# A graph-attention kernel on one core: the mean for rows without edges moved from TensorE and VectorE to GpSimd

## The chip, the cores and the metric

The kernel runs on one core of one Trainium2 chip. The metric is the device time of one execution in microseconds (us), the median of several runs. An engine is named TensorE (PE; PEld is its weight load), VectorE (DVE), ScalarE (ACT), GpSimd (POOL) or SyncE (SP); each has a queue of its own that it works through in order, and waits on semaphores where it needs another's result.

## What is computed

The input is x (6144 x 128), a sparse 0/1 matrix adj (6144 x 6144, about two entries in a row), the keys and values `input` (6144 x 128) and weights. Two attention layers follow each other, both over the columns that a row of adj marks:

```python
def _L0_gnn_ref(xx_anchor, input, adj, weight):
    anchor_adj = jnp.einsum('md,de,ne->mn', xx_anchor, weight, input)
    scores = jnp.where(adj > 0, anchor_adj, NEG_PAD)
    atten = jax.nn.softmax(scores / TEMPERATURE, axis=1)
    return atten @ input
...
h = jnp.maximum(_layernorm(x, axis=-1), 0.0)
x = x + _L0_gnn_ref(h, L0_gnn_input, adj, L0_gnn_weight)
h = jnp.maximum(_layernorm(x, axis=-1), 0.0)
x = x + _L1_gnn_ref(h, L1_gnn_W, L1_gnn_a, adj, 6144)
```

A row of adj without any entry has the same score in every column, so its softmax is uniform, and the first layer's result for it is the mean of `input` over all rows. That mean is what the change is about. The second layer (a leaky-relu attention with a threshold of 0.0001 on the weights) gives such a row nothing.

## The kernel before

The 6144 rows are 48 tiles of 128, in 12 blocks of four tiles (`SIZES`, `NB = 12`, `B = 4`). The columns are three thirds (`G = 3`). A block so has 12 "edge tiles", one for each tile and third; each holds up to 128 edges, one on a partition.

Every engine runs the same loop over n, in which several blocks are in work at once, each one stage further: block n is loaded and folded, n-1 gets its lists of columns, n-2 its scores, n-3 its softmax and attention, n-4 the second layer's projection. I call one turn of that loop a stage.

SyncE loads adj in pieces of 1 MB into a ring of five. ScalarE turns a piece into signs (L848), TensorE folds the signs into keys (L1412), and VectorE reads the column numbers out of them (`find` L1004, `decode`, `list_columns`). `columns_of_edges` ends with the index lists (L1084, L1086) that POOL waits for. POOL then issues indirect DMAs, each of which brings one row per partition: `neighbours(b, first, last)` gathers the rows of `input` for the edges of block b into X (L797, 12 DMAs), and `records(g, first, last)` gathers rows of the projected table of third g, for the second layer (L805, one DMA for each tile). The last block's X lies in the arena, in the room of the load ring.

VectorE forms the score of an edge from X (`score`, L1115), the softmax (`centre`, `normalise`) and the share of each edge, `p_e` (L1172). `shares` multiplies the one-hot matrix of the edge tile, in fp8, with `p_e` to RTp (L1174, 128x1536), and TensorE's `attend` sums RTp times X over the three thirds in PSUM (L1505). `p_e` lies in a PSUM bank, SB; so do the second layer's shares (`shares_of`, in S3).

For rows without edges `rows_without_edges` (L1203) makes, for each tile, the identity times the flags `empty_all`, and `attend` adds one more matmul of that with the mean of `input`, `mean_b` (L1507), to the same sum. `add_attention` (L1210) adds the sum to x and takes the norms of the second layer. The projection of the second layer is written to the tables in DRAM (`store`), one block at a time; when the last block of a third is stored (`third_stored`), its records can be gathered.

After block 11 the second layer runs over six groups of eight tiles. `take(i)` (L1297) waits for the records of group i; L1356 forms the products with the shares and L1625 the sums.

What sets the order is each engine's code as written by hand. POOL's before the change, from the loop's last turns on:

```python
                pool.wait_ge(folded, T * G)
                third_stored(1)
                records(1, 0, 12)
                neighbours(NB - 1, 0, BG)
                records(1, 12, 5 * Q)
                records(0, FROM[NB - 1], T)
                third_stored(2)
                records(2, 0, 2 * Q)
```

## Time and profile before

| | us |
|---|---|
| median of three runs | 670.65 |
| lowest and highest | 668.12, 672.45 |
| the profiled execution | 668.12 |
| its span in the profile | 666.6 |
| VectorE busy | 490.8 (74%) |
| ScalarE busy | 407.2 (61%) |
| TensorE busy | 399.5 (60%) |
| POOL busy | 286.5 (43%) |

Busy time is an average over the run. Up to about 449 us adj is loaded and the DMA engines move some 330 to 425 GB/s; afterwards they move 50 to 130, and the engines work on what is left of the first layer and on the second. A line of the chain of waits says what released the next piece of work, so it is the place to see what an instruction is worth.

### The profile page before, as it was taken

How to read it: one execution, taken by the hardware profiler on the slowest of the kernel's cores; microseconds unless marked ns; L12 is line 12 of the kernel's file. 1: busy time of each engine (PE TensorE's matmuls, PEld its weight loads, DVE VectorE, ACT ScalarE, POOL GpSimd, SP SyncE). 2: the span in 40 equal slices, each digit the busy share in tenths (PEclk: the TensorE clock that was granted, in tenths of full speed). 3: DMA queues.
4: the chain of work that ended last, by engine and by line, in shares of the span. 5: the costliest groups of instructions: out<-in, count | busy, mean ns of one | idle time of the engine just before them, and what ended most of it. 6: DMA issues, size and time to landing. Idle time of an engine off the chain costs nothing.

```text
span 666.6 us, 9873 instructions
## 1 busy us (share of the span) xinstructions
PE 399.5 (60%) x3043; PEld 274.6 (41%) x3043; DVE 490.8 (74%) x2173; ACT 407.2 (61%) x424; POOL 286.5 (43%) x329
## 2 busy tenths in 40 slices
PE   3146174757878787777868685765561621536654
PEld 1012032435554555444636363544450521536653
DVE  0006949798989898987989896979865513679994
ACT  6247579777898989979998988974220110022232
POOL 6000042240606060605147574747777777777000
PEclk9666587979797979988989998978875655657777
DMA  8999979999999999999999999961222232234222
GB/s 330 401 425 420 418 250 392 374 354 368 361 349 402 393 403 382 406 412 378 344 408 395 401 398 410 395 252 52 69 69 56 70 101 53 54 85 132 86 80 82
DMA packets 37479, 186.78 MB, mean 280 GB/s; under 512 B 7856, under 2 KB 8112, under 8 KB 18864
## 3 DMA queue, kind: packets, MB, share of 16 engines
q1 hardware_dynamic: 28208, 167.02, 64.0%
q0 software_dynamic: 9216, 19.11, 9.6%
q8 instruction: 25, 0.41, 0.2%
q14 instruction: 30, 0.25, 0.1%
HBM read 179.73 MB, written 6.37 MB: 279 GB/s over the span
## 4 chain that ended last, share of the span: by engine, by line
DVE 47%; PE 12%; POOL 12%; issue 11%; DMA 9%; ACT 8%; DVEq 0%; SPq 0%; POOLq 0%; ACTq 0%
DMA arena<-in_adj 8%; POOL arena L805 6%; PE K L1412 4%; ACT arena L848 4%; DVE keys L1004 3%; DVE G L1115 3%; ACT R_all L877 2%; DVE RTp L1174 2%; POOL X L797 2%; POOL arena L797 2%; DVE stats L1189 1%; DVE stats L1212 1%; DVE cand L1034 1%; DVE cand L1022 1%; POOL E L805 1%
## 5 line engine op out<-in xcount | busy, mean ns | idle before, releaser
L848 ACT ACTIVATE arena<-arena,half_c 128x2048 fp8e4<-128x2048 int32 x144 | 282.0, 1998 | 41.7 <-DMA arena<-in_adj 33.4
L797 POOL DMA_INDIRECT X<-in_L_gnn_input,idx_all x132 | 125.9, 953 | 279.9 <-DVE idx_near L1086 243.0
L1412 PE MATMUL K<-arena,bits 128*128 128x512 fp8e4 x576 | 167.1, 430 | 23.2 <-ACT arena L848 23.1
L805 POOL DMA_INDIRECT arena<-table,idx_near x96 | 92.8, 967 | 29.9 <-issue 29.0
L1412 PEld LDWEIGHTS K<-arena,bits 128*128 128x128 bf16 x576 | 59.5, 108 | 94.1 <-ACT arena L848 30.5
L1004 DVE MAX8 keys<-K 128x8 int32<-128x128 f32 x192 | 42.3, 281 | 56.9 <-PE K L1412 56.8
L805 POOL DMA_INDIRECT E<-table,idx_near x48 | 45.8, 955 | 15.4 <-issue 14.3
L1410 PE MATMUL K<-key_add,key_one 128*128 128x512 bf16 x48 | 20.8, 433 | 46.0 <-ACT arena L848 23.8
L1505 PE MATMUL W<-X,RTp 128*128 128x128 f32 x240 | 37.6, 298 | 4.6 <-DVE RTp L1174 4.3
L877 ACT CAST R_all<-G 128x512 fp8e4<-128x512 f32 x36 | 19.8, 587 | 30.6 <-PE G L1446 30.6
L1424 PE MATMUL G<-g,R_all 128*128 128x128 bf16 x324 | 26.1, 232 | 18.5 <-DVE g L1137 9.6
L1505 PEld LDWEIGHTS W<-X,RTp 128*128 128x128 f32 x240 | 33.8, 212 | 8.1 <-issue 7.8
L973 ACT ACTIVATE above<-above,zero_c 128x24 f32<-128x24 f32 x6 | 1.9, 314 | 52.8 <-DVE above L1342 52.8
L1424 PEld LDWEIGHTS G<-g,R_all 128*128 128x128 fp8e4 x324 | 21.4, 104 | 28.2 <-DVE g L1137 14.5
L1492 PE MATMUL SB<-mi,R_all 128*128 128x6 bf16 x144 | 5.7, 168 | 42.3 <-DVE mi L1157 42.2
L910 ACT ACTIVATE hid<-x_all,shift,rstd 128x128 f32<-128x128 f32 x48 | 19.8, 481 | 16.8 <-DVE shift L1224 16.7
L1115 DVE SCALAR_TENSOR_TENSOR G<-G,X 128x128 f32<-128x128 f32 x99 | 26.1, 323 | 3.1 <-PE G L1424 3.0
L1410 PEld LDWEIGHTS K<-key_add,key_one 128*128 128x128 bf16 x48 | 4.8, 99 | 54.5 <-issue 27.2
L1538 PE MATMUL W<-w_sb,hid_t 128*128 128x128 f32 x96 | 24.0, 342 | 3.7 <-ACT hid_t L917 3.7
L1492 PEld LDWEIGHTS SB<-mi,R_all 128*128 128x128 fp8e4 x144 | 4.6, 101 | 47.6 <-DVE mi L1157 47.6
L1075 DVE TENSOR_TENSOR ohs_all<-slot_of,SA 128x192 bf16<-128x192 bf16 x12 | 4.2, 354 | 24.4 <-PE SA L1470 24.4
L1174 DVE TENSOR_TENSOR RTp<-RT_all,SB 128x1536 f32<-128x1536 fp8e4 x12 | 21.0, 1753 | 0.4
(253 smaller groups left out, 975.9 us busy)
## 6 DMA issues: line engine op xcount, KB each, us to landing
arena<-in_adj SPq DMA_DIRECT2D x144, 1024.0 KB, 9.9
table<-hs SPq DMA_DIRECT2D x12, 262.0 KB, 8.8
hs<-table SPq DMA_DIRECT2D x12, 262.0 KB, 2.6
E<-in_L_gnn_input SPq DMA_DIRECT2D x1, 3072.0 KB, 25.8
out_x<-x_all SPq DMA_DIRECT2D x12, 256.0 KB, 2.0
x_all<-in_x SPq DMA_DIRECT2D x1, 2560.0 KB, 19.3
X<-in_L_gnn_input,idx_all POOLq DMA_INDIRECT x132, 5.4
arena<-table,idx_near POOLq DMA_INDIRECT x96, 2.5
```

Of the source, the lines that this page charges most:

```text
L797: pool.indirect_dma_start(out=x_of(b)[:, e, :], out_offset=None, in_=inp, in_offset=bass.IndirectOffsetOnAxis(ap=idx_all[:, at:at + 1], ax ...
L805: pool.indirect_dma_start(out=E[g][:, t, :], out_offset=None, in_=tables[g], in_offset=bass.IndirectOffsetOnAxis(ap=idx_near[:, t, g:g + 1 ...
L848: nc.scalar.activation(sign[:, load % RING, :], ring[:, load % RING, :], ACT.Sign, bias=half_c[:], scale=1.0, saturate=False).then_inc(sig ...
L877: nc.scalar.copy(R_all[:, bass.ds(FROM[b] * G + i, width), :], one_hot_bank(i // 4)[:, 0:width * P].rearrange("p (e r) -> p e r", r=P), sa ...
L1004: last = nc.vector.max(keys[:, b % 2, u, q, :], K[tile % 2][:, q * w:(q + 1) * w])
L1115: last = stt(prod, prod, 1.0, x_of(b)[:, e, :], ALU.mult, ALU.mult, accum_out=s_e[:, b % 2, e:e + 1])
L1174: tt(RTp[:, 0:n_e], RT_all[:, edges(b), :], p_e[:, 0:n_e].unsqueeze(2).broadcast_to([P, n_e, P]), ALU.mult).then_inc(RTp_r, 1)
L1410: mm(bank_[:], key_one[:], key_add[:], start=True, stop=False)
L1412: last = mm(bank_[:], bits[:, third * TB + j, :], sign[:, load % RING, j * FOLD:(j + 1) * FOLD], start=False, stop=(third == G - 1 and j = ...
L1424: last = mm(spread_bank(t)[:, g * P:(g + 1) * P], R_all[:, (FROM[b] + t) * G + g, :], g3[:, c, t, :], start=(c == 0), stop=(c == PIECES - 1))
L1505: mm(att_of(b)[:, t * D:(t + 1) * D], RTp[:, e, :], x_of(b)[:, e, :], start=(g == 0), stop=False)
L1538: mm(W1[:, t * D:(t + 1) * D], hid_t[:, t, :], w_sb[:, 1, :], start=True, stop=True)
```

## The change

The mean for rows without edges no longer goes through TensorE. POOL forms `mean_w`, the mean times the flags of the block's rows (`scale_mean`), and adds it to x in place (`add_mean`); VectorE's `add_attention` waits for that addition (`mean_added`) instead of `hx_r`, for which POOL now waits. `rows_without_edges`, `no_row` and the extra matmul are gone. In POOL's queue each pair of products stands in the middle of the 12 gathers of a later block, and the last records and gathers are split anew. `p_e` becomes a tile in SBUF, and the second layer's shares stay in `w_e`, also SBUF.

```diff
-        no_row = sb("no_row", [P, B, P])
+        mean_w = sb("mean_w", [P, B, D])
...
+        p_e = sb("p_e", [P, BG])
...
-        p_e = SB[:, 288:288 + BG]
-
-        def shares_of(i):
-            return S3[i % 2][:, 256:256 + QG]
...
+                def scale_mean(b):
+
+                    if b == 0:
+                        pool.wait_ge(mean_kept, 1)
+                    pool.wait_ge(empty_r, b + 1)
+                    size = SIZES[b]
+                    link(pool.tensor_tensor(mean_w[:, 0:size], mean_b[:].unsqueeze(1).broadcast_to([P, size, D]),
+                                            empty_all[:, tiles(b)].unsqueeze(2).broadcast_to([P, size, D]), ALU.mult))
+
+                def add_mean(b):
+
+                    pool.wait_ge(hx_r, b + 1)
+                    pool.tensor_tensor(x_all[:, tiles(b), :], x_all[:, tiles(b), :], mean_w[:, 0:SIZES[b]], ALU.add
+                                       ).then_inc(mean_added, 1)
+                    pool.wait_ge(mean_added, b + 1)
...
-                    neighbours(n - 1, 0, BG)
+                    neighbours(n - 1, 0, BG // 2)
+                    if n >= 2:
+                        scale_mean(n - 2)
+                        add_mean(n - 2)
+                    neighbours(n - 1, BG // 2, BG)
...
                 pool.wait_ge(folded, T * G)
+                scale_mean(NB - 2)
+                add_mean(NB - 2)
                 third_stored(1)
-                records(1, 0, 12)
-                neighbours(NB - 1, 0, BG)
-                records(1, 12, 5 * Q)
+                records(1, 0, 2 * Q)
+                neighbours(NB - 1, 0, BG // 2)
+                scale_mean(NB - 1)
+                add_mean(NB - 1)
+                neighbours(NB - 1, BG // 2, BG)
+                records(1, 2 * Q, 5 * Q)
...
-                def rows_without_edges(b):
-
-                    wait(dve, att_r, b)
-                    for t in range(SIZES[b]):
-                        last = ts(no_row[:, t, :], ident[:], empty_all[:, FROM[b] + t:FROM[b] + t + 1], None, ALU.mult)
-                    last.then_inc(no_row_r, 1)
-
                 def add_attention(b):
 
-                    dve.wait_ge(hx_r, b + 1)
+                    dve.wait_ge(mean_added, b + 1)
...
-                    link(tt(shares_of(i), w_e, spread_shares(i)[:, :, PK - 1], ALU.mult))
+                    link(tt(w_e, w_e, spread_shares(i)[:, :, PK - 1], ALU.mult))
...
-                    w = shares_of(j // 2)[:, (j % 2) * BG:(j % 2 + 1) * BG]
+                    w = w_e[:, (j % 2) * BG:(j % 2 + 1) * BG]
...
-                    pe.wait_ge(no_row_r, b + 1)
...
-                            mm(att_of(b)[:, t * D:(t + 1) * D], RTp[:, e, :], x_of(b)[:, e, :],
-                               start=(g == 0), stop=False)
-                        last = mm(att_of(b)[:, t * D:(t + 1) * D], no_row[:, t, :], mean_b[:], start=False, stop=True)
+                            last = mm(att_of(b)[:, t * D:(t + 1) * D], RTp[:, e, :], x_of(b)[:, e, :],
+                                      start=(g == 0), stop=(g == G - 1))
```

On POOL, from block 10's gathers to the end of block 11's, before the change. X is a block's gathered rows, E and arena are the rooms for the records and for block 11's gathers, `table` is a table of the second layer:

```order
L797 DMA X<-in_L_gnn_input,idx_all 128x128 x12
L805 DMA E<-table,idx_near 128x131 x8
L805 DMA arena<-table,idx_near 128x131 x12
L797 DMA arena<-in_L_gnn_input,idx_all 128x128 x12
L805 DMA arena<-table,idx_near 128x131 x28
L805 DMA E<-table,idx_near 128x131 x4
L805 DMA arena<-table,idx_near 128x131 x56
```

And now, on the same stretch:

```order
L793 DMA X<-in_L_gnn_input,idx_all 128x128 x6
L804 TENSOR_TENSOR mean_w<-mean_b,empty_all 128x512
L810 TENSOR_TENSOR x_all<-x_all,mean_w 128x512
L793 DMA X<-in_L_gnn_input,idx_all 128x128 x6
L817 DMA E<-table,idx_near 128x131 x8
L804 TENSOR_TENSOR mean_w<-mean_b,empty_all 128x512
L810 TENSOR_TENSOR x_all<-x_all,mean_w 128x512
L817 DMA arena<-table,idx_near 128x131 x16
L793 DMA arena<-in_L_gnn_input,idx_all 128x128 x6
L804 TENSOR_TENSOR mean_w<-mean_b,empty_all 128x512
L810 TENSOR_TENSOR x_all<-x_all,mean_w 128x512
L793 DMA arena<-in_L_gnn_input,idx_all 128x128 x6
```

Block 10's gathers are split in two with the pair for block 9 between them, the pair for block 10 follows the first table's records, 16 records in place of 12 stand ahead of block 11's gathers, and those are split around the pair for block 11.

On VectorE, at the end of a stage of the repeated part, before (mie and d_e belong to the shares of block n-2, the rest to the next stage's `decode`):

```order
L1156 CAST mi<-mi_w 128x4x2
L1157 TENSOR_TENSOR mi<-mi_w,mi 128x4x2
L1004 MAX keys<-K 128x8 x4
L1203 TENSOR_SCALAR no_row<-ident,empty_all 128x128 x4
L1163 TENSOR_REDUCE mie<-SB 128x24
L1166 TENSOR_TENSOR d_e<-s_e,mie 128x12
L45 ISA
L1013 CAST code_f<-keys 128x128
L1015 TENSOR_TENSOR over_key<-over_key,keys 128x16
...
L1025 TENSOR_TENSOR over_rest<-over_rest,code_f 128x128
L1172 TENSOR_TENSOR SB<-x_e,mie 128x12
L1174 TENSOR_TENSOR RTp<-RT_all,SB 128x1536
```

And now:

```order
L1177 CAST mi<-mi_w 128x4x2
L1178 TENSOR_TENSOR mi<-mi_w,mi 128x4x2
L1025 MAX keys<-K 128x8 x4
L1184 TENSOR_REDUCE mie<-SB 128x24
L1187 TENSOR_TENSOR d_e<-s_e,mie 128x12
L45 ISA
L1034 CAST code_f<-keys 128x128
L1036 TENSOR_TENSOR over_key<-over_key,keys 128x16
...
L1046 TENSOR_TENSOR over_rest<-over_rest,code_f 128x128
L1193 TENSOR_TENSOR p_e<-x_e,mie 128x12
L1195 TENSOR_TENSOR RTp<-RT_all,p_e 128x1536
```

The four products between the last MAX and the sums of `mie` are gone, and the share `p_e` is written to a tile of its own.

## Rows read from the trace of the kernel before

**Rows 1.** The page, part 4: shares of the chain that ended last, by engine.
```profile
DVE 47%; PE 12%; POOL 12%; issue 11%; DMA 9%; ACT 8%; DVEq 0%; SPq 0%; POOLq 0%; ACTq 0%
```

**Rows 2.** Busy us by stretch: PE, PEld, DVE, ACT, POOL, clock, DMA share, GB/s.
```profile
199.71:234.20 34.49, 26.50 (x207) 17.75 (x206) 31.08 (x151) 31.70 (x33) 11.47 (x13) 0.90 1.01 399
268.68:305.31 36.63, 27.38 (x207) 17.45 (x206) 31.19 (x150) 32.03 (x33) 11.47 (x13) 0.91 1.02 408
374.45:412.19 37.74, 25.55 (x207) 16.89 (x206) 30.76 (x150) 32.08 (x33) 23.06 (x25) 0.95 1.02 402
412.19:449.14 36.95, 26.94 (x205) 17.00 (x204) 31.13 (x150) 31.63 (x32) 22.50 (x24) 0.91 0.88 342
```

**Rows 3.** The chain of waits, 199 to 235: start, us, engine, tile, line.
```profile
207.56 0.77 DVE no_row L1203 x4
...
212.76 1.75 DVE RTp L1174
...
223.69 1.51 DVE G L1115 x12
```

**Rows 4.** Waits of the whole run: engine, tile, line, waited for, us, times, longest.
```profile
POOL X L797 <- DVE idx_near L1086: 243.0, 11, 78.3
...
DVE G L1115 <- DMA arena<-in_L_gnn_input,idx_all: 7.9, 1, 7.9
```

**Rows 5.** POOL in order of time, 449 to 585: start and duration.
```profile
449.14 0.95 POOL L797 DMA_INDIRECT X<-in_L_gnn_input,idx_all  x1 [6.64 <-DVE idx_near L1086]
...
474.31 0.95 POOL L805 DMA_INDIRECT arena<-table,idx_near  x1 [0.30 <-issue]
...
489.58 0.95 POOL L797 DMA_INDIRECT arena<-in_L_gnn_input,idx_all  x1 [0.31 <-issue]
...
503.47 0.95 POOL L797 DMA_INDIRECT arena<-in_L_gnn_input,idx_all  x1 [0.31 <-issue]
...
543.50 0.95 POOL L805 DMA_INDIRECT E<-table,idx_near  x1 [0.30 <-issue]
545.34 0.95 POOL L805 DMA_INDIRECT arena<-table,idx_near  x1 [0.89 <-DMA table<-hs]
...
584.73 0.95 POOL L805 DMA_INDIRECT arena<-table,idx_near  x1 [0.30 <-issue]
```

**Rows 6.** The chain of waits, 503 to 545.
```profile
503.47 2.48 DMA arena<-in_L_gnn_input,idx_all
...
524.97 0.43 PE K L1507 x2
...
528.58 0.24 PE K L1507 x2
...
542.28 2.32 DMA table<-hs
```

**Rows 7.** POOL's groups by shape: count, busy us, mean ns.
```profile
L750 POOL MEMSET key_add<- 128x512 bf16 x1 | 0.5, 538 | 0.0
...
L771 POOL TENSOR_SCALAR_AFFINE_SELECT ident<-ident 128x128 f32<-128x128 f32 x1 | 0.3, 294 | 0.1
```

**Rows 8.** POOL's gathers of neighbours, line L797.
```profile
DMA to landing us min/median/max: 2.4/4.8/6.6
```

**Rows 9.** POOL in order of time, 213 to 214.
```profile
213.23 0.95 POOL L797 DMA_INDIRECT X<-in_L_gnn_input,idx_all  x1 [0.30 <-issue]
```

**Rows 10.** All engines in order of time, 205.5 to 206.6.
```profile
205.61 0.95 POOL L797 DMA_INDIRECT X<-in_L_gnn_input,idx_all  x1 [0.30 <-issue]
...
206.13 0.42 DVE L1156 CAST mi<-mi_w 128x8 bf16<-128x8 f32 x1
```

**Rows 11.** The cast of line L1156: ns min/median/max.
```profile
L1156 DVE CAST mi<-mi_w x12: 172/420/425, 131.2 to 517.2; 128x8 bf16<-128x8 f32 x12
```

**Rows 12.** All engines in order of time, at 402.9.
```profile
402.61 0.76 DVE L1128 TENSOR_TENSOR pick<-ohs_all,s 128x576 bf16<-128x576 bf16 x1
...
402.97 1.21 POOL L805 DMA_INDIRECT E<-table,idx_near  x1 [0.30 <-issue]
```

More of the change, by code:

```diff
@@ L592, in fast_path @@
         wt_r, wt_kept, ws_r, mean_r, init_r = sem("wt_r"), sem("wt_kept"), sem("ws_r"), sem("mean_r"), sem("init_r")
-        ws_kept, mean_kept, inp_summed, no_row_r, RT_r = (sem(s) for s in (
-            "ws_kept", "mean_kept", "inp_summed", "no_row_r", "RT_r"))
+        ws_kept, mean_kept, inp_summed, empty_r, mean_added, RT_r = (sem(s) for s in (
+            "ws_kept", "mean_kept", "inp_summed", "empty_r", "mean_added", "RT_r"))
         signed, folded, keys_used = sem("signed"), sem("folded"), sem("keys_used")
@@ L1051, in spread_lists @@
                     tt(over_list[:, 0:size], over_list[:, 0:size], lists[:, 0:size, SLOTS - 1], ALU.max)
-                    ts(empty_all[:, tiles(b)], cum[:, 0, 0:size], 0.0, None, ALU.is_equal)
+                    ts(empty_all[:, tiles(b)], cum[:, 0, 0:size], 0.0, None, ALU.is_equal).then_inc(empty_r, 1)
                     per_third = lists[:, 0:size].unsqueeze(2).broadcast_to([P, size, G, SLOTS])
@@ L1274, in _ @@
                     if 0 <= b2 < NB:
-                        rows_without_edges(b2)
                         differences(b2)
```

## Prediction

> **What bounds the kernel now.** I read the page's chain of work first, then the chain in order of time, then what VectorE and GpSimd (POOL) wait for, because the change moves work from one to the other. VectorE carries 47% of the chain and POOL 12% [rows 1]. The two shares lie in different parts of the run.
>
> Up to 449 us the kernel repeats a stage for each block of four tiles. In the quiet stretches that takes 34.49 us, of which VectorE is busy 31.08 [rows 2]; the four `no_row` products stand on the chain with 0.77 us [rows 3]. Three stretches are longer, 36.63, 37.74 and 36.95 us, at nearly the same VectorE work [rows 2]. In this part POOL has time: it waits 243.0 us in total for the indices [rows 4], and its 12 gathers of a block fill some 15 us.
>
> From 449.14 the chain runs through POOL's queue. It issues one indirect DMA every 1.25 us without a gap: 12 gathers for block 10 and 8 records of the first table (to 474.31), 12 records of the second table (to 489.58), 12 gathers for block 11, the last issued at 503.47 [rows 5] and landed 2.48 us later [rows 6]. VectorE waits for that landing 7.9 us [rows 4]; it is the only block whose gathers are waited for. From there a chain of VectorE, TensorE and ScalarE work ends with the store of the last block of the table, 542.28 plus 2.32 [rows 6]. POOL's own records that need no store end at 543.50 plus 0.95, so POOL and the store finish together, and 32 more records run from 545.34 to 584.73 [rows 5]. What is left after that is the second layer on VectorE.
>
> **The change part by part.** The sum is made against the profiled execution's 668.12 us (span 666.6).
>
> (a) Records ahead of the last gathers. The second table's records before block 11's gathers go from 12 to 16. The 12 took 489.58 - 474.31 = 15.27 us, 1.27 each [rows 5], so four cost 5.0 us. Block 11's gathers are already late, so all of it is on the path: +5.0.
>
> (b) Three pairs of POOL products on that path. POOL now multiplies the mean by the empty-row flags and adds it to x, 128x512 each, once per block. The pairs for blocks 9, 10 and 11 stand in the queue after 449.14 and before the last gather. No such instruction is in the trace. The nearest rows: a fill of 128x512 takes 0.54 us, with nothing read; a select on 128x128 with one input takes 0.29 [rows 7], of which perhaps 0.1 is fixed, so 1.5 ns per element or about 0.86 us at 512. A second input adds to that; I take 1.15 us per product and 0.15 for each wait on its end, 2.6 a pair. The ends are 1.3 (two fills and short waits) and 3.8 (1.6 us per product, three times a fill's elements, and 0.3 a wait). Three pairs: +7.8, between 3.9 and 11.4.
>
> The Trainium skill's GPSIMD Engine Reference, section 3.1, gives 4497 ns for an addition of two inputs of 2048 elements; a quarter is an estimate of 1.12 us per product and 7.6 us for the three pairs, and no run here shows one yet.
>
> (c) The four matmuls with the mean leave `attend`. Four rows of two, 0.43 down to 0.24 us, lie on the chain of block 11 behind its gathers [rows 6]; together 1.2 us: -1.2. Block 11's `no_row` products at that place run beside TensorE's work and give nothing. In the repeated stage TensorE is busy 26.5 of 34.49 us [rows 2], so nothing either.
>
> (d) `no_row` leaves VectorE. Nine blocks' products (0 to 8) come before 449.14. At 0.77 each that is 6.9 at most; in the longer stretches, where the adjacency loads keep ScalarE waiting, part is lost, so I take 7.5 of them: -5.8.
>
> (e) VectorE held by the POOL products. POOL and VectorE are seen to hold each other. The cast of L1156 takes 172 ns at best and 420 in the median [rows 11]; in the case shown it starts at 206.13 and ends at 206.55, together with a POOL DMA that runs from 205.61 to 206.56 [rows 10]. The pair falls six gathers after the indices, at about 207 in the stretch shown, among small conversions and products of exactly that kind. The four MAX of `find` at that place read PSUM and may cover the first product, so I take 0.2 us held by the first, 1.0 by the second, less the 0.25 that the displaced gathers cost there now: 0.95 a pair, on 8 pairs, +7.6. The ends are 0 and 2.0 a pair.
>
> The same from the Trainium skill, SBUF — State Buffer, section "Who interferes with whom": the shared port pair is an exclusive lock held for a whole instruction, against VectorE instructions in a two-port mode or with two SBUF inputs. By it the hold is up to the product's full length twice; the 0.25 us of the cast agrees with a lock near the DMA's end.
>
> (f) `p_e` and the second layer's shares move from PSUM to SBUF, so the 1.75 us product RTp has both inputs in SBUF. Its own time stays: it is one result per element either way. What it does to POOL is another matter. With its factor in PSUM it lets POOL pass: RTp starts at 212.76 [rows 3] and the POOL DMA at 213.23 takes the usual 0.95 [rows 9]. L1128, with both inputs in SBUF, runs 402.61 to 403.37, and the POOL DMA that starts at 402.97 takes 1.21 [rows 12], 0.26 longer. The DMA seems to need something near its start that such a product keeps. A 1.75 us product against issues 1.25 us apart costs between 0.5 and 1.75, in the mean 1.1. Two such products (blocks 9 and 10) fall on POOL's queue before the last gather, +2.2, and two of the second layer between 545 and 585, +2.2; the ends are 0 and 3.5 for each two.
>
> (g) What stays free. `add_attention` now waits for POOL's addition: a pair is done at about 209.5 in the stretch shown, and VectorE's addition for that block closes the stretch, at 234, so 25 us of POOL's queue cover it; were POOL later than that, VectorE's whole queue would stand behind the wait, and TensorE and ScalarE behind it. The second half of the gathers is delayed by a pair and by RTp, 3.7 us. The last one was issued at 213.23 [rows 9] and landings take up to 6.6 [rows 8], so 219.8, against its use at 223.69 [rows 3]: 3.9 us of cover, just enough, 0 to 1 a stage if not. In the tail, blocks 9 and 10 have their additions long before VectorE needs them. Semaphore counts and the dropped wait on `no_row` cost nothing on TensorE, since RTp comes later than they did.
>
> Sum: 5.0 + 7.8 - 1.2 - 5.8 + 7.6 + 4.4 = +17.8, or 685.9. The profiled execution lies 2.5 under the median of the three runs, 670.65; I add 1 for that and say 687.
>
> **The rivals.** They are worked against 668.12, with the same 1 added.
>
> No hold. POOL's products and RTp do not touch anybody: (e) and (f) fall away, +5.8, 675, within 1%. For it speaks that most POOL rows are 0.95 beside a busy VectorE; against it rows 10 to 12.
>
> Full holds. Each product holds VectorE for nearly all its length, 2.0 a pair (+16.0), RTp costs 3.5 twice (+7.0) and the pairs take 3.3 each (+9.9): with 5.0 - 1.2 - 5.8 that is +30.9, 700. Gathers that land late for `score` would act the same way.
>
> Faster. The mechanism is the slack in the three long stretches: 2.1 + 3.2 + 2.5 = 7.8 us over 34.49 [rows 2]. If VectorE, relieved of `no_row`, lets ScalarE free the load ring sooner, they may shrink to the quiet length. With no hold and pairs of 1.3: 5.0 + 3.9 - 1.2 - 6.9 - 7.8 = -7.0, 662. It decides once the stages give back more than the 7.7 us that the tail adds. Against it: DMA is busy all through those stretches (share 1.02 [rows 2]), which VectorE does not change.
>
> The change may not do what it says: if VectorE waits for the POOL addition, as it would when POOL is over 25 us behind, the stage grows; POOL's 6.64 us of idle time before 449.14 [rows 5] speaks against that.
>
> **How the numbers follow.** Partial holds, my forecast, 0.52 (678 to 694); no hold 0.20; full holds 0.21; faster 0.05; VectorE waiting 0.02. The low end takes in the no-hold case at 675 with 3 us for shorter pairs, 672; the high end reaches 697, most of the way to full holds. Under 1% is about what a measurement of this kernel can't tell from no change, 664 to 677.4: same 0.19, from the no-hold case and little of the forecast's low side; faster 0.05; slower 0.76.
>
> **What would show it.** After the change: products on POOL of about 1.15 us; 16 records and six gathers, then a pair, then six gathers before the last landing, some 13 to 17 us later than 505.95 counted from the indices of block 10; VectorE's wait for it 20 to 23 us instead of 7.9; the quiet stage at 34.5 to 35 us, not 33.7; POOL DMAs longer than 0.95 beside RTp. The forecast is wrong if the stage takes 33.7 us (no hold), if it grows over 36 us (full holds), or if the last gather is not waited for.

## The result and the profile after

After the change the kernel takes 692.54 us (median of 4 runs, 689.64 to 692.93), before it 670.16 us (4 runs, 668.12 to 672.45). The ratio is 1.0331, with a 95% interval from 1.0293 to 1.0367: slower by 22 us.

The profiled execution of after took 695.36 us with a span of 693.6; that of before 668.12 with 666.6. The spans thus differ by 27.0 us, 5 more than the medians, because the profiled execution of before is the quickest of its four and that of after the slowest of its own, 2.8 over the median. The table places all 27.0; some 5 of them belong to these two executions rather than to the change, and nothing here tells in which line.

| Part of the span | before | after | difference | forecast |
|---|---|---|---|---|
| start to the indices of block 10 (first gather of block 10 on POOL) | 449.14 | 463.61 | +14.5 | +1.8 (d, e) |
| from there to the issue of the last gather | 54.33 | 67.75 | +13.4 | +15.0 (a, b, f) |
| issue of the last gather to the first record of the third table | 41.87 | 40.17 | -1.7 | -1.2 (c) |
| from there to the 32nd record of that table | 39.39 | 40.34 | +0.9 | +2.2 (f) |
| to the end | 81.87 | 81.7 | -0.1 | 0 |

Shares of the chain that ended last, from part 4 of the page of after. VectorE's share has gone from 47% to 53% [rows 1], and POOL's has stayed at 12%: where the stages repeat, the work added on POOL is paid on VectorE.

```profile
DVE 53%; POOL 12%; issue 11%; PE 11%; DMA 7%; ACT 4%; SPq 0%; DVEq 0%; POOLq 0%
```

A stage of the repeated part, in stretches of after (us; PE, PEld, DVE, ACT, POOL busy; clock, DMA share, GB/s). It stands against the first of [rows 2].

```profile
202.37:239.75 37.38, 25.59 (x196) 15.94 (x197) 32.70 (x148) 31.81 (x33) 14.17 (x14) 0.91 0.98 378
```

The stage has grown from 34.49 to 37.38 us, +2.89. VectorE is busy 1.6 us longer (32.70 against 31.08) although `no_row` has left it, and idle 1.3 us longer (37.38 - 32.70 against 34.49 - 31.08). Measured from one `add_attention` to the next, the last eight stages ahead of the indices of block 10 last:

```
before: 34.48 34.49 34.47 36.64 34.49 34.65 37.74 37.30   sum 284.3
after:  37.40 37.38 37.39 37.40 37.28 37.36 37.19 36.88   sum 298.3
```

The five quiet stages grow by 2.7 to 2.9 us each, together 14.2. The three that were long already change by +0.8, -0.6 and -0.4: there the added work falls into time in which VectorE had waited anyway. ScalarE's wait for the adjacency loads is 22.0 us in the whole run, where it was 33.4.

The 1.6 us of VectorE work is seen where the pair of POOL products runs. VectorE in order of time:

```profile
209.08 0.17 DVE L1175 CAST mi<-mi 128x8 bf16<-128x8 f32 x1
209.29 1.72 DVE L1176 TENSOR_TENSOR mi_w<-mi 128x8 f32<-128x8 f32 x1
211.05 0.17 DVE L1177 CAST mi<-mi_w 128x8 bf16<-128x8 f32 x1
211.25 1.11 DVE L1178 TENSOR_TENSOR mi<-mi_w,mi 128x8 bf16<-128x8 f32 x1
```

And POOL at the same place:

```profile
208.97 0.94 POOL L793 DMA_INDIRECT X<-in_L_gnn_input,idx_all  x1 [0.30 <-issue]
209.93 1.05 POOL L804 TENSOR_TENSOR mean_w<-mean_b,empty_all 128x512 f32<-128x512 f32 x1
211.06 1.28 POOL L810 TENSOR_TENSOR x_all<-x_all,mean_w 128x512 f32<-128x512 f32 x1
212.61 0.98 POOL L793 DMA_INDIRECT X<-in_L_gnn_input,idx_all  x1 [0.27 <-POOL x_all L810]
```

Two VectorE products of 128x8 elements with both inputs in SBUF take 1.72 and 1.11 us where they took 0.17 each. The first ends at 211.01, 0.03 after the first POOL product (209.93 + 1.05 = 210.98), the second at 212.36, 0.02 after the second (211.06 + 1.28 = 212.34). Nine of the twelve blocks show the same two durations; in the three where no POOL product runs beside them (131, 504 and 545 us) both take 0.17.

The 1.3 us of idle time lies at the other end of the stage. The chain of waits of after, where the last folds of the adjacency are released by VectorE:

```profile
232.45 0.45 issue
232.90 1.91 PE K L1425 x4
234.81 0.44 PE G L1459
```

The stretches 232 to 236 of after and 227 to 231 of before hold the same four folds (same columns as above), after first, then before:

```profile
232.00:236.00 4.00, 2.85 (x7) 0.98 (x9) 2.61 (x12) 1.69 (x3) 0.00 (x0) 0.57 1.00 401
```
```profile
227.00:231.00 4.00, 2.80 (x23) 1.47 (x24) 2.61 (x12) 3.38 (x5) 0.00 (x0) 1.00 1.00 399
```

The granted clock is 0.57 there, near the lower level of 1.2 GHz, and was 1.00, the full 2.4 GHz. The folds take 1.91 us instead of 1.03 and the prefix sums behind them 1.06 instead of 0.59, and VectorE waits for the lists.

TensorE's pause ahead of the folds isn't longer than before. TensorE in order of time shows 2.63 us of idle time in after (the first row below) and 2.23 in before, but the trace of after has only 18 records of the 48 matmuls that open a round of folds (L1423), while their 48 weight loads are all there. The 0.4 us more are such a matmul that went unrecorded. The kernel with another order of the tail (below), whose stages are as long as those of after, has all 48, in lines numbered one lower (the other two rows):

```profile
232.90 1.91 PE L1425 MATMUL K<-arena,bits 128*128 128x512 fp8e4 x4 [2.63 <-DVE keys L1025]
```
```profile
232.73 0.61 PE L1422 MATMUL K<-key_add,key_one 128*128 128x512 bf16 x1 [2.23 <-DVE keys L1024]
233.13 1.91 PE L1424 MATMUL K<-arena,bits 128*128 128x512 fp8e4 x4
```

So the pause is 2.23 us before and after the change, and the clock at its end is another.

Three rows of the list of waits of after. The block whose gathers are late now waits 17.8 us instead of 7.9 [rows 4]:

```profile
POOL X L793 <- DVE idx_near L1107: 233.8, 11, 79.2
...
DVE ohs_all L1096 <- PE SA L1483: 28.1, 12, 3.6
...
DVE G L1136 <- DMA arena<-in_L_gnn_input,idx_all: 17.8, 1, 17.8
```

POOL in order of time, 463 to 612, which answers to [rows 5]:

```profile
463.61 0.94 POOL L793 DMA_INDIRECT X<-in_L_gnn_input,idx_all  x1 [4.24 <-DVE idx_near L1107]
...
479.77 1.44 POOL L793 DMA_INDIRECT X<-in_L_gnn_input,idx_all  x1 [0.30 <-issue]
...
490.31 0.94 POOL L817 DMA_INDIRECT E<-table,idx_near  x1 [0.30 <-issue]
491.26 1.06 POOL L804 TENSOR_TENSOR mean_w<-mean_b,empty_all 128x512 f32<-128x512 f32 x1
492.40 1.26 POOL L810 TENSOR_TENSOR x_all<-x_all,mean_w 128x512 f32<-128x512 f32 x1
493.93 0.98 POOL L817 DMA_INDIRECT arena<-table,idx_near  x1 [0.27 <-POOL x_all L810]
...
506.46 2.19 POOL L817 DMA_INDIRECT arena<-table,idx_near  x1 [0.30 <-issue]
...
531.36 0.94 POOL L793 DMA_INDIRECT arena<-in_L_gnn_input,idx_all  x1 [0.30 <-issue]
...
567.34 0.94 POOL L817 DMA_INDIRECT E<-table,idx_near  x1 [0.30 <-issue]
571.53 0.94 POOL L817 DMA_INDIRECT arena<-table,idx_near  x1 [3.25 <-DMA table<-hs]
...
611.87 0.94 POOL L817 DMA_INDIRECT arena<-table,idx_near  x1 [0.30 <-issue]
```

A pair takes 2.39 us of the queue more than the 0.30 that stood there (490.31 + 0.94 + 0.30 = 491.55, against 493.93). The two DMAs of 1.44 and 2.19 us stand beside RTp. POOL's early records now end 3.25 us before the store lets it go on, where they ended together.

### The profile page after: what moved, and what is told of

It is laid out like the page before. It is cut to its first block, busy times and chain, and to the rows that moved or that the text cites. A ratio compares the mean times of both kernels' runs of the same rounds, so it can differ in the third digit from the quotient of the medians.

```text
span 693.6 us, 9649 instructions
## 1 busy us (share of the span) xinstructions
PE 394.2 (57%) x2916; PEld 267.0 (38%) x2947; DVE 505.4 (73%) x2125; ACT 407.1 (59%) x424; POOL 324.6 (47%) x353
## 4 chain that ended last, share of the span: by engine, by line
DVE 53%; POOL 12%; issue 11%; PE 11%; DMA 7%; ACT 4%; SPq 0%; DVEq 0%; POOLq 0%
POOL arena L817 7%; DMA arena<-in_adj 6%; PE K L1425 5%; DVE G L1136 3%; DVE keys L1025 3%; DVE RTp L1195 2%; DVE mi_w L1176 2%; ACT R_all L898 2%; DVE cand L1055 2%; POOL X L793 2%; POOL arena L793 2%; DVE cand L1043 1%; DVE stats L1210 1%; ACT arena L869 1%; DVE mi L1178 1%
## 5 line engine op out<-in xcount | busy, mean ns | idle before, releaser
L793 POOL DMA_INDIRECT X<-in_L_gnn_input,idx_all x132 | 129.6, 982 | 270.4 <-DVE idx_near L1107 233.8
L1425 PE MATMUL K<-arena,bits 128*128 128x512 fp8e4 x576 | 168.9, 434 | 52.5 <-ACT arena L869 26.8
L817 POOL DMA_INDIRECT arena<-table,idx_near x96 | 99.7, 1039 | 32.2 <-issue 28.7
L1517 PE MATMUL W<-X,RTp 128*128 128x128 f32 x240 | 32.9, 300 | 2.9 <-DVE RTp L1195 1.5
L1517 PEld LDWEIGHTS W<-X,RTp 128*128 128x128 f32 x240 | 31.4, 213 | 7.2 <-issue 7.1
L1549 PE MATMUL W<-w_sb,hid_t 128*128 128x128 f32 x96 | 26.8, 374 | 2.7 <-ACT hid_t L938 2.7
L1136 DVE SCALAR_TENSOR_TENSOR G<-G,X 128x128 f32<-128x128 f32 x99 | 26.0, 324 | 1.4 <-PE G L1437 1.3
L1423 PEld LDWEIGHTS K<-key_add,key_one 128*128 128x128 bf16 x48 | 4.8, 99 | 54.3 <-issue 26.5
L938 ACT COPY hid_t<-W 128x512 f32<-128x512 f32 x12 | 7.0, 585 | 30.6 <-PE W L1540 30.6
L918 ACT ACTIVATE ex<-sc,zero_c 128x64 f32<-128x64 f32 x12 | 4.2, 348 | 32.6 <-DVE sc L1167 32.6
```

What stands on the lines that cost most here:

```text
L793: pool.indirect_dma_start(out=x_of(b)[:, e, :], out_offset=None, in_=inp, in_offset=bass.IndirectOffsetOnAxis(ap=idx_all[:, at:at + 1], ax ...
L817: pool.indirect_dma_start(out=E[g][:, t, :], out_offset=None, in_=tables[g], in_offset=bass.IndirectOffsetOnAxis(ap=idx_near[:, t, g:g + 1 ...
L1136: last = stt(prod, prod, 1.0, x_of(b)[:, e, :], ALU.mult, ALU.mult, accum_out=s_e[:, b % 2, e:e + 1])
L1425: last = mm(bank_[:], bits[:, third * TB + j, :], sign[:, load % RING, j * FOLD:(j + 1) * FOLD], start=False, stop=(third == G - 1 and j = ...
L1517: last = mm(att_of(b)[:, t * D:(t + 1) * D], RTp[:, e, :], x_of(b)[:, e, :], start=(g == 0), stop=(g == G - 1))
L1549: mm(W1[:, t * D:(t + 1) * D], hid_t[:, t, :], w_sb[:, 1, :], start=True, stop=True)
```

## The experiments

Each ran three rounds or more beside the kernel before, whose medians then lay near 668 us, and ratios are to that; kernels are best compared by them. The stages given are the same eight as above. They are read from one profiled execution of each kernel.

| | median, us | ratio to before | 95% interval |
|---|---|---|---|
| after | 692.54 | 1.0331 | 1.0293 to 1.0367 |
| after, shares in PSUM | 689.15 | 1.0317 | 1.0282 to 1.0352 |
| after, four zero matmuls | 693.92 | 1.0385 | 1.0356 to 1.0413 |
| after, other order of the tail | 687.58 | 1.0309 | 1.0252 to 1.0367 |
| after without the products | 670.03 | 1.0029 | 0.9998 to 1.0059 |
| after, pair beside the scores | 678.63 | 1.0136 | 1.0095 to 1.0177 |
| after, TensorE's pause filled | 688.16 | 1.0296 | 1.0262 to 1.0329 |
| before without the mean's matmuls | 668.67 | 1.0002 | 0.9977 to 1.0027 |
| before, shares in SBUF | 672.22 | 1.0067 | 1.0039 to 1.0095 |
| before, TensorE's pause filled | 665.43 | 0.9953 | 0.9930 to 0.9975 |
| hybrid | 663.33 | 0.9909 | 0.9883 to 0.9935 |
| hybrid, pause filled | 663.99 | 0.9928 | 0.9903 to 0.9954 |

**Without the products.** The change as it stands, but POOL multiplies and adds nothing.

```diff
-                    link(pool.tensor_tensor(mean_w[:, 0:size], mean_b[:].unsqueeze(1)..., empty_all[:, tiles(b)]..., ALU.mult))
...
-                    pool.tensor_tensor(x_all[:, tiles(b), :], x_all[:, tiles(b), :], mean_w[:, 0:SIZES[b]], ALU.add
-                                       ).then_inc(mean_added, 1)
+                    pool.sem_inc(mean_added, 1)
```

> The changed kernel without POOL's two products per block: the mean for rows without edges is left out of the result; waits and order stay. If the stage's growth from 34.49 to 37.39 us is the products holding VectorE (2.5 us a pair) and the clock drop follows from that hold, the stage falls to about 33.7 us; if the clock drop comes from the missing matmuls alone, it stays at 35.0. The tail loses three pairs, 7.2 us. So 692.5 - 7.2 - 8*3.7 = about 658 by the first, 668 by the second.

Measured: 670.03 us, 1.0029; the forecast was 658 or 668. The two instructions on POOL, 12 times 2.33 us of POOL time, carry nearly all of the 3.3%. The stage did not settle on one of the two lengths expected. The eight are 34.97, 33.70, 34.97, 33.72, 33.69, 35.43, 37.38 and 36.91 us, so the quiet ones go back and forth between two. TensorE in order of time, in one stage and in the next:

```profile
192.46 0.61 PE L1419 MATMUL K<-key_add,key_one 128*128 128x512 bf16 x1 [2.23 <-DVE keys L1021]
192.85 1.91 PE L1421 MATMUL K<-arena,bits 128*128 128x512 fp8e4 x4
...
227.43 0.39 PE L1419 MATMUL K<-key_add,key_one 128*128 128x512 bf16 x1 [2.23 <-DVE keys L1021]
227.65 1.03 PE L1421 MATMUL K<-arena,bits 128*128 128x512 fp8e4 x4
```

The same work after the same pause of 2.23 us takes 1.91 us once and 1.03 the other time. 33.70 is 34.49 less the 0.78 of `no_row`, so term (d) is worth its full price in a stage at full clock; 34.97 is that plus 1.27 for the folds at the lower clock. The quiet stage of after, 37.38, then splits into 34.49 - 0.78 + 1.27 + 2.4 for the products.

**Do the missing matmuls lower the clock?** The change takes 48 matmuls from TensorE, so a clock that falls could be their absence. Two runs: after with four matmuls of zeros put back in `attend` per block, and before with the mean's matmuls taken out (the empty rows' mean is left out there).

```diff
+                        last = mm(att_of(b)[:, t * D:(t + 1) * D], zero_row[:], mean_b[:], start=False, stop=True)
```

> The changed kernel, with four matmuls per block put back into the attention where the mean's matmuls stood, now with a tile of zeros, so that they add nothing. Theory (TensorE's granted clock falls before the last folds of a stage because it has less work there): the four folds at that place go back from 1.9 to 0.9 us, the stage shrinks from 37.39 to about 36.1 us, and the run from 692.5 to about 684 although 1.2 us return in the tail. Rival (the clock falls because VectorE is held and TensorE waits longer, not for the want of those matmuls): the stage stays at 37.4 and the run is 0 to 1 us slower than the changed kernel.

```diff
-                        last = mm(att_of(b)[:, t * D:(t + 1) * D], no_row[:, t, :], mean_b[:], start=False, stop=True)
```

> The kernel before with the mean's matmuls taken out of the attention; the no_row products stay on VectorE, and the mean for rows without edges is missing from the result. Theory (the clock falls because TensorE has less work before the last folds): stages of 34.49 become 35.7, idx of block 10 is 5 to 8 us later, and the run 5 us slower than before in spite of 1.2 us saved in the tail. Rival (the clock falls for the phase at which a stage's work meets it, whatever is taken out): the stages stay at 34.5 and the run is 0 to 1.5 us faster than before.

Measured: 1.0385 with the zeros (stages 37.01, 36.59, 36.13, then 37.40 and 37.40), and 1.0002 without the mean's matmuls (stages 36.62, 34.55, 34.36, 34.47, 36.81). By the theory all the folds should be short with the zeros and long without the matmuls. But with the zeros the last five stages have folds of 1.87 to 1.91 us, and without the matmuls five of the eight have 1.03, where before has six. So the missing matmuls don't decide the clock. What the zeros did show is that 37.40 and 36.13 both occur, 1.27 apart. They made the kernel slower than the 0 to 1 us expected (1.0385 against 1.0331, 3.6 us); in the traces 2.0 of that lie between the indices of block 10 and the first record of the third table (109.96 us against 107.92), and the rest I can't place.

**Fill the pause.** Twenty small matmuls on TensorE between the last block of `spread` and the last folds, once on after and once on before.

```diff
                         spread(b2, 3)
+                        for _ in range(20):
+                            mm(SB[:, 304:432], tri_lt[:], tri_le[:], start=True, stop=True)
```

> The changed kernel with 20 extra bf16 matmuls of 128 columns per stage, into PSUM columns that nobody reads, in the pause of TensorE between the last spread and the last four folds of a stage. Theory (the granted clock falls over that pause, and the four folds then take 1.9 instead of 0.9 us on the chain): the clock stays up, the stage goes from 37.39 to 36.1 us, 6 to 9 us less than the changed kernel (1.033 times before becomes about 1.022). Rival (the clock falls for something else, such as the phase of the stage): stage and time stay, or some stages only get shorter.

> The kernel before with the same 20 extra matmuls per stage and nothing else. Its quiet stages of 34.49 us already have the full clock at the last folds, so they stay; by the theory the stage of 36.63 us at 268 to 305, in which the folds and the spread ran at the lower clock, shrinks towards 34.5, 0 to 3 us less than before. By the rival nothing changes.

A stage and the folds' stretch of after with the pause filled:

```profile
199.15:235.27 36.12, 26.36 (x219) 17.56 (x217) 32.72 (x148) 31.81 (x33) 14.20 (x14) 0.91 0.97 371
229.00:233.00 4.00, 3.01 (x32) 1.68 (x33) 2.41 (x11) 3.75 (x5) 0.00 (x0) 1.00 1.01 386
```

The clock is 1.00 at the folds, and all eight stages last 36.1 to 36.3 us where they lasted 36.9 to 37.4. So 1.27 of the quiet stage's growth is TensorE's clock, and what is left, 36.13 - 34.49 = 1.64, is the growth of VectorE's busy time (32.72 - 31.08 = 1.64).

The whole run gains less than the stages: 1.0296, from 1.0331, is 2.3 us where 6 to 9 were expected, and the intervals overlap. The eight stages give back 8.7 us in the traces, but the profiled execution of after is the slowest of that kernel, and this one, 685.81 us, the quickest of its four. Its granted clock over the whole run is 0.803; the two that took 688.9 us have 0.791. The filler may so not have held the clock in every stage of every execution, and what the clock costs after in a usual execution is less sure than the 1.27 us of the stages shown.

On before the same filler gives 0.9953 (0.9930 to 0.9975), and the single stage of 36.64 is gone (34.45 in its place), though the first stage has grown from 34.48 to 35.54.

**Move the pair beside VectorE's scores.** The products stay as they are, but stand behind all 12 gathers, at the time at which VectorE computes the scores with one input in PSUM (L1136).

```diff
-                    neighbours(n - 1, 0, BG // 2)
-                    if n >= 2:
-                        scale_mean(n - 2)
-                        add_mean(n - 2)
-                    neighbours(n - 1, BG // 2, BG)
+                    neighbours(n - 1, 0, BG)
...
+                    if n >= 2:
+                        pool.wait_ge(spread_r, FROM[n - 1] + 1)
+                        scale_mean(n - 2)
+                        add_mean(n - 2)
```

> The changed kernel with POOL's pair moved within the stage: after all 12 gathers (and the records, where there are some) and after TensorE's first spread of the next block, so that it runs beside VectorE's score products, each of which reads one input from PSUM and one from SBUF. Theory (a POOL product holds only VectorE instructions that have two inputs in SBUF or copy within it): no 1.74 us product of mi_w and no 1.11 us product of mi any more, the stage falls from 37.39 by 2.4 to 35.0 where the clock still falls before the last folds and to 33.7 where it does not; the run to 675 to 682 on a chip where the changed kernel takes 690. Rival (any VectorE work beside a POOL product is slowed): the score products grow instead and the stage stays above 36 us.

Measured: 678.63 us, 1.0136, by the ratios 13 us below after for the same arithmetic. The instructions that had been held, over all blocks:

```profile
L1176 DVE TENSOR_TENSOR mi_w<-mi x12: 166/166/168, 130.2 to 526.0; 128x8 f32<-128x8 f32 x12
...
L1178 DVE TENSOR_TENSOR mi<-mi_w,mi x12: 166/167/168, 130.6 to 526.4; 128x8 bf16<-128x8 f32 x12
```

Both are back at 0.17 us. POOL and VectorE now stand beside each other in this way, POOL first, then VectorE:

```profile
219.03 1.04 POOL L804 TENSOR_TENSOR mean_w<-mean_b,empty_all 128x512 f32<-128x512 f32 x1 [6.12 <-PE G L1437]
220.15 1.27 POOL L810 TENSOR_TENSOR x_all<-x_all,mean_w 128x512 f32<-128x512 f32 x1
```
```profile
219.95 0.29 DVE L1136 SCALAR_TENSOR_TENSOR G<-G,X 128x128 f32<-128x128 f32 x1
...
220.66 0.33 DVE L1136 SCALAR_TENSOR_TENSOR G<-G,X 128x128 f32<-128x128 f32 x1
```

The scores' products, with one input in PSUM, keep their 0.33 us right through a POOL product that reads and writes SBUF. The quiet stages are 33.64, 34.91, 33.63, 34.91, 33.64: no hold, and again the two levels of the clock. So it is not POOL's work that costs VectorE time but which VectorE instruction stands beside it.

**Shares in PSUM or in SBUF.** The change's second part alone, taken out of after and put into before.

```diff
-        p_e = sb("p_e", [P, BG])
+        p_e = SB[:, 288:288 + BG]
...
-                    link(tt(w_e, w_e, spread_shares(i)[:, :, PK - 1], ALU.mult))
+                    link(tt(shares_of(i), w_e, spread_shares(i)[:, :, PK - 1], ALU.mult))
```

> The changed kernel with the edge shares of both layers back in PSUM, nothing else. Theory (a POOL DMA is held by a VectorE product with both inputs in SBUF): the two long DMAs of the trace after, 2.19 and 1.44 us before the last gather, and the 1.49 and 1.67 us ones after 599, fall back to 0.95, so 2 to 3 us less than the changed kernel (about 689.5 for a changed kernel at 692.5). Rival (where the shares lie does not matter): within 0.5 us of the changed kernel and the long DMAs stay.

Before gets the opposite edit.

> The kernel before with the edge shares of both layers in SBUF, nothing else. Theory (two SBUF inputs hold POOL's DMA): long DMAs of 1.4 to 2.4 us beside RTp; where POOL's queue is the chain, two before the last gather and two between 545 and 585, each 0.5 to 1.3 us, so +2 to +4 us over the kernel before. Rival (POOL has room for it): within 1 us of before.

Measured: after with the shares in PSUM 1.0317, which cannot be told from after's 1.0331 in time, though the long DMAs are gone as the theory says (between the indices of block 10 and the end of the 32 records of the third table none takes over 1.0 us). Before with them in SBUF takes 1.0067 (1.0039 to 1.0095), a small loss, but clear of the noise and near the 2 to 4 us expected. The mechanism is seen in the latter, all engines in order of time:

```profile
212.76 1.76 DVE L1171 TENSOR_TENSOR RTp<-RT_all,p_e 128x1536 f32<-128x1536 fp8e4 x1
...
213.24 2.10 POOL L794 DMA_INDIRECT X<-in_L_gnn_input,idx_all  x1 [0.30 <-issue]
```

In [rows 9] the same gather, at 213.23 beside an RTp that starts at the same 212.76 [rows 3] with its factor in PSUM, takes 0.95 us. With both inputs in SBUF it takes 2.10, and RTp itself the same 1.76. The last gather comes 56.70 us after the indices of block 10, where it came 54.33: +2.4, against a forecast of +2.2. The 32 records of the third table take 41.72 us instead of 39.39, +2.3, against +2.2. In after with the shares in PSUM it comes at 65.91, in after at 67.75.

**The order of the tail.** Is the lateness of the last gathers the path? In after, the first 12 records of the second table stand ahead of block 11's gathers again, and the pairs for blocks 10 and 11 behind them.

```diff
-                scale_mean(NB - 2)
-                add_mean(NB - 2)
                 third_stored(1)
-                records(1, 0, 2 * Q)
-                neighbours(NB - 1, 0, BG // 2)
+                records(1, 0, 12)
+                neighbours(NB - 1, 0, BG)
+                scale_mean(NB - 2)
+                add_mean(NB - 2)
                 scale_mean(NB - 1)
                 add_mean(NB - 1)
-                neighbours(NB - 1, BG // 2, BG)
-                records(1, 2 * Q, 5 * Q)
+                records(1, 12, 5 * Q)
```

> The changed kernel with the end of POOL's queue ordered anew: 12 records, all 12 gathers of block 11, and only then the products for blocks 10 and 11. Theory of the prediction (what stands ahead of the last gather is paid in full: 5.0 for four records and 2.4 for each pair): 9.8 us less, about 683. Rival (POOL's total work up to the store of the last block bounds the tail, since it ends only 2.3 us ahead of the store in the trace after): the last gather lands 9.8 us earlier, but the run gains only 2 to 3 us, about 690.

Measured: 687.58 us, 1.0309 (1.0252 to 1.0367), so the gain on after's 1.0331 is within the noise, and far from 9.8 us. The profiled execution took 695.0 us, the other three 685.8 to 687.9, so its trace is read for this stretch only. POOL in order of time:

```profile
464.94 0.94 POOL L793 DMA_INDIRECT X<-in_L_gnn_input,idx_all  x1 [4.80 <-DVE idx_near L1106]
...
523.09 0.94 POOL L793 DMA_INDIRECT arena<-in_L_gnn_input,idx_all  x1 [0.30 <-issue]
...
569.65 0.94 POOL L817 DMA_INDIRECT E<-table,idx_near  x1 [0.30 <-issue]
570.90 0.94 POOL L817 DMA_INDIRECT arena<-table,idx_near  x1 [0.30 <-issue]
```

The last gather comes 58.15 us after the indices of block 10 instead of 67.75, 9.6 earlier, and VectorE waits 8.1 us for it instead of 17.8. But the third table's first record comes after 105.96 instead of 107.92, only 2.0 earlier. The wait for the store is gone and POOL's queue has no gap at all. In this stretch POOL has two ways to be late, the store behind the last gather and its own work, and before they came out equal, within 0.6 us [rows 5].

**A hybrid.** From before: for blocks 0 to 5 the products on POOL, beside the scores, with a matmul of zeros in place of the mean's; for blocks 6 to 11, whose stages leave POOL less time, `no_row` and its matmuls as before; shares in PSUM.

```diff
+                    if 2 <= n and n - 2 < ON_POOL:
+                        pool.wait_ge(spread_r, FROM[n - 1] + 1)
+                        scale_mean(n - 2)
+                        add_mean(n - 2)
...
+                    if b < ON_POOL:
+                        return
```

> The kernel before, with POOL's two products only for blocks 0 to 5 and placed beside the score products; TensorE multiplies zeros for these blocks, blocks 6 to 11 go through no_row and the mean's matmul, shares stay in PSUM, and the tail is untouched. If the products hold nothing there and the clock stays up, five to six stages lose 0.78 us each: 4 us less than before, and faster than both kernels. If the clock falls in every second stage, as without the products in the changed kernel (34.98 and 33.70 in turn), the gain is under 1 us.

The last of the experiments adds the filler of the pause to it.

> The hybrid (POOL's products for blocks 0 to 5 beside the score products, shares in PSUM, mean matmuls for the later blocks) with the same 20 extra matmuls in TensorE's pause. Theory: every one of its stages takes 33.7 us instead of 33.7 and 34.9 in turn, 2 to 4 us less than the hybrid, 0.985 to 0.988 times before. Rival: the extra matmuls change nothing or cost up to 1 us, 0.991 to 0.993.

Measured: 663.33 us, 0.9909 (0.9883 to 0.9935), quicker than both kernels. Its stages are 34.92, 33.64, 34.92, 33.66, 34.60, 37.07, 36.60, 34.72. The clock does fall in every second quiet stage, for which under 1 us of gain was expected; the gain is 6 us by the ratio. In the traces the eight stages give 4.1 of it (280.1 us against 284.3). Two of them, 33.66 and 34.72 where before has 36.64 and 37.30, are 5.6 shorter, more than the whole; why they are isn't shown. With the filler the quiet stages all last 33.65, as the clock would have it, but the whole stays at 0.9928 (0.9903 to 0.9954): the later stages grow (34.02, 34.22, 37.27, 36.74, 36.67) and the sum of the eight is 279.9 us against 280.1. What the early stages give, the later ones take, so the 2 to 4 us expected of the filler did not come. The adjacency loads, at a DMA share of 1.01 and 1.02 all through [rows 2], may be what takes it; that wasn't isolated.

## Why the prediction was right and wrong

It said slower, 687 us with a range of 672 to 697; measured were 692.54. The direction and the range held, the mechanism in part. In the spans the change cost 27.0 us where the sum had 17.8. The stages up to block 10's indices grew by 14.5 where 1.8 were forecast; the rest grew by 12.6 where 16.0 were. So the number is near for two reasons that the prediction can't claim: terms of the tail that were too large made up for a part of the stages, and the medians lie 5 us closer together than the profiled executions. By the prediction's own list of signs its forecast of partial holds was wrong in size: the stage grew over 36 us, the sign of full holds. VectorE's wait for the last gather came to 17.8 us against 20 to 23; the delay of that gather, 13.4, lies within the 13 to 17 forecast.

**(e), the hold of VectorE, was mis-sized.** The prediction took 0.95 us a pair: 0.2 for the first product, 1.0 for the second, less 0.25. Measured are 1.56 and 0.94 (1.73 - 0.17 in the median, and 1.11 - 0.17), less the 0.25 that the cast of L1156 had cost [rows 10, 11]: 2.25. The stage asks for 2.4; 0.15 of it I can't place. The step that failed is that the MAX instructions might cover the first product. They stand behind the pair (212.28), and the first product is met by `mi_w`, the product just ahead of the cast that the prediction looked at. The 2.25 are slightly over the 2.0 of the rival "full holds". By the Trainium skill, SBUF — State Buffer, section "Who interferes with whom", a VectorE instruction with two SBUF inputs contends with a GpSimd instruction that reads SBUF, and one with at most one SBUF input (outside the two-port modes) doesn't. The traces agree: the products of 128x8 are held, and the scores of L1136, beside the same POOL product, are not.

**TensorE's clock was not in the sum at all.** It adds 1.27 us to each quiet stage of after that was profiled. The filled pause shows that it is the clock; the stages of the run without products show that the same pause of 2.23 us may or may not cost it. That the change causes it isn't shown: the pause has kept its length, and stages of either kind occur with the hold (37.4 and once 36.13 us with the zero matmuls, the same with the shares in PSUM) and without it (34.97 and 33.70 without the products). With it, (d) and (e) together are -0.78 - 0.25 + 1.56 + 0.94 + 1.27 = +2.74 of the 2.89 of a quiet stage. Five such stages make the 14.2, where the prediction had 1.8 for all.

**(d), `no_row`, held.** 0.78 a stage in the quiet ones, as without the products 33.70 stands for 34.49. That it loses part in the long stages was right too, but the same holds for the losses: those stages hardly grew (+0.8, -0.6, -0.4). The prediction allowed for that in (d) and not in (e).

**(b), the pair's price, held.** 2.39 us against 2.6. The products take 1.05 and 1.28 us against 1.15; the waits less. The Trainium skill's figure scaled to this size (an estimate from its GPSIMD Engine Reference, section 3.1) was 1.12, between the two.

**(a) held along its chain, but is worth less alone.** The 4 records do move the last gather by 5.0, and the last gather moved by 13.4 in all (5.0 + 3 x 2.39 + 1.7 beside RTp, less 0.5 by which other DMAs were shorter). The chain through that gather and the store is the one that ends last after the change, as POOL waits 3.25 us for the store, so the sum was right to follow it: from the indices of block 10 to the third table's first record 96.20 us became 107.92, +11.7, where a, b, f and c gave 13.8. What the prediction left out is the second chain. The early records ended at 544.45 and the store at 544.60, and the pairs and the longer DMAs lengthen POOL's own work too; only the four records, which merely change places, don't. With the order of the tail put back, POOL's own work bounds the stretch at 105.96, 9.8 of the 11.7, and 9.6 us less of lateness bring only 2.0. So "all of it is on the path" holds in the sum, and by this run taking (a) out again would give back some 2 us, not 5.0.

**(c) can't be confirmed at its size.** From the last landing to the first record of the third table 39.4 us became 37.8, -1.6 against -1.2. But the same stretch differs as much between kernels that all lack these matmuls. Counted from the issue of the last gather it is 40.17 us in after, 41.80 with the shares in PSUM, 41.33 with the pause filled, and 41.87 before. Where POOL waits there for the store, five kernels without the matmuls have 41.2 in the mean and five with them, or with zeros in their place, 41.9, so some 0.7 is a better figure for the term.

**(f) held in kind.** The gather beside RTp is held: 0.95 to 2.10, +1.15 against 1.1 in the mean. Before the last gather the two cost 0.49 and 1.24, together 1.7 against 2.2; between the third table's records +0.9 against 2.2, where before with the shares in SBUF had +2.3. How many DMAs begin beside such a product, and how early in it, differs from kernel to kernel. The same section of the Trainium skill infers that a VectorE `tensor_tensor`, which takes only the read side of the shared port pair, doesn't hold up the generation of DMA descriptors. The 2.10 us measured beside RTp speak against that for an indirect DMA, and the measurement decides. (g) held: no stage waits for `mean_added`, nor for gathers but in the last block.

Of the rivals, "no hold" and "VectorE waits for the addition" did not come about. "Full holds" had the right size of hold in the stages; it came out higher (700) because its price of RTp and of the pairs was not paid, and it had nothing for the clock either. The sign that the prediction gave for it, a stage over 36 us, did appear, with 37.4; 1.27 of that is the clock, and the 36.1 without it are still over 36. "Faster" rested on slack in the long stages. It is there, and it absorbed the losses of these stages instead of giving anything back.

What stays open: what decides, after the same pause of 2.23 us, between folds of 1.03 and of 1.91 us, and so why the quiet stages of before have the first and those of after the second; why `mi_w` is held from 209.29, 0.64 us before the first POOL product's recorded start, while the same product before, 0.32 us after the start of a gather (205.93 and 205.61), passed in 0.17; and which part of the 27.0 is peculiar to the two profiled executions.

## What to carry to other kernels

Before moving elementwise work from VectorE to GpSimd, look at which VectorE instructions will run beside it: small ones with two SBUF inputs were held here to the end of the GpSimd instruction, ones with an input in PSUM were not, and with the same work at another place in the queue a stage took 2.5 us less (34.91 against 37.39, both at the lower clock). Where two chains end together, a queue and the landing it feeds, price an edit on both and take the later one. And read the granted clock of a TensorE burst behind a pause in several stages, not in one: here the same pause of 2.23 us went with a stage 1.27 us longer in some and not in others. Before calling one pause longer than another, see that the list has a record for every instruction.

## What the runs showed of the hardware

A GpSimd product of 128x512 fp32 elements took 1.05 us with both inputs broadcast and 1.28 us in place, and a pair with its waits 2.39 us of the queue. VectorE products of eight elements per partition, 0.17 us of work, took 1.72 and 1.11 us and ended within 0.03 us of the GpSimd product beside them. The hold goes the other way too: an indirect DMA of GpSimd took 2.10 us instead of 0.95 beside a VectorE product of 1.76 us with both inputs in SBUF, and 0.95 beside the same product with one in PSUM. TensorE's granted clock fell over a pause of 2.23 us in some stages and not in others. With twenty matmuls of 128 columns in that pause (1.28 us of TensorE time) the four folds took 1.03 us in all eight stages of the profiled execution, and the quiet stages of after that had been at 37.4 us were 1.27 shorter.
